# Attention on 8 cores: denominators copied out of their bank, one wait per tile ahead of the value products, and projections of the last pairs in smaller portions

**Profiler page.** One profiled execution on the slowest core, in us unless ns is written; L12 is line 12 of the kernel. 1 busy time (PEld: TensorE's weight loads), 2 busy tenths in 40 slices (PEclk: granted clock), 3 DMA queues, 4 the chain that ended last, 5 costly groups with the idle time before them and its releaser, 6 DMA issues.

```text
span 2752.3 us, 104469 instructions; the slowest of 8 cores (2733.2 to 2752.3 us)
## 1 busy us (share of the span) xinstructions
PE 2436.6 (89%) x48023; PEld 1427.6 (52%) x48107; DVE 798.7 (29%) x1257; ACT 2244.6 (82%) x2698; POOL 105.6 (4%) x112
## 2 busy tenths in 40 slices
PE   4899788999899989999999989889898988877898
PEld 2455444556555656555555555555555554443443
DVE  4566663121121212212121111111111110116665
ACT  3333566999899989999999999999999999984553
POOL 1000001000000000000000000000000020002100
PEclk9999999999999999999999999999999999998999
DMA  9420786231231232132034122312311262010101
GB/s 219 105 63 17 210 268 211 84 120 49 80 109 57 79 88 78 49 120 69 26 125 148 49 79 94 87 49 94 117 49 69 95 126 49 3 59 5 62 39 54
DMA packets 69625, 244.38 MB, mean 89 GB/s; under 512 B 21828, under 2 KB 28100, under 8 KB 52808
## 3 DMA queue, kind: packets, MB, share of 16 engines
q1 hardware_dynamic: 31496, 185.10, 19.6%
q0 software_dynamic: 36256, 52.43, 8.6%
q10 hardware_dynamic: 1440, 0.16, 0.1%
HBM read 214.61 MB, written 41.94 MB: 93 GB/s over the span
## 4 chain that ended last, share of the span: by engine, by line
PE 45%; ACT 44%; DVE 4%; issue 3%; DMA 3%; another core or an unknown queue 0%; POOL 0%; ACTq 0%; DVEq 0%; POOLq 0%
ACT Pr L1147 43%; PE PS L888 8%; PE PS L867 8%; PE PS L923 7%; PE PS L703 4%; PE PS L897 3%; PE PS L687 3%; PE PS L996 2%; PE PS L1005 2%; PE PS L986 2%; PE PS L961 1%; DMA wkq<-w_qk 1%; DVE bst L330 1%; DMA v_d<-vst 1%; PE PS L671 1%
## 5 line engine op out<-in xcount | busy, mean ns | idle before, releaser
L1147 ACT ACTIVATE Pr<-PS 128x912 bf16<-128x912 f32 x2304 | 1922.0, 971 | 91.5 <-PE PS L867 91.1
L867 PE MATMUL PS<-qT,kT 64*128 64x228 bf16 x9216 | 714.2, 262 | 135.0 <-ACT Pr L1147 127.0
L888 PE MATMUL PS<-Pr,Vp 128*32 128x228 bf16 x18432 | 753.9, 264 | 20.9 <-ACT Pr L1147 11.9
L867 PEld LDWEIGHTS PS<-qT,kT 64*128 64x128 bf16 x9216 | 322.0, 94 | 590.3 <-ACT Pr L1147 505.5
L897 PE MATMUL PS<-Pr,f 128*32 128x228 bf16 x9216 | 623.1, 259 | 5.3 <-issue 5.3
L888 PEld LDWEIGHTS PS<-Pr,Vp 128*32 128x32 bf16 x18432 | 403.4, 95 | 178.3 <-issue 147.2
L923 PE MATMUL PS<-xTg,wkq 128*32 128x512 bf16 (+1 forms) x4704 | 311.0, 371 | 22.2 <-DMA wkq<-w_qk 16.3
L486 DVE TENSOR_SCALAR kT<-PS,bqk_s 128x512 bf16<-128x512 f32 x112 | 84.1, 751 | 696.5 <-PE PS L923 696.5
L897 PEld LDWEIGHTS PS<-Pr,f 128*32 128x32 bf16 x9216 | 252.5, 98 | 8.4 <-issue 8.1
L506 DVE RECIPROCAL vd<-PS 128x228 f32<-128x228 f32 x72 | 114.0, 1583 | 198.3 <-PE PS L932 198.3
L923 PEld LDWEIGHTS PS<-xTg,wkq 128*32 128x32 bf16 x4704 | 120.9, 96 | 76.0 <-issue 31.8
(11 more groups left out here) (146 smaller groups left out, 1600.0 us busy)
## 6 DMA issues: line engine op xcount, KB each, us to landing
xTg<-xT_d SPq DMA_DIRECT2D x112, 1024.0 KB, 4.9
Vp<-x_k SPq DMA_DIRECT2D x12, 2048.0 KB, 14.7
xT_d<-xTg SPq DMA_DIRECT2D x16, 1024.0 KB, 8.5
v_d<-vst POOLq DMA_DIRECT2D x32, 512.0 KB, 6.1
Vp<-v_d POOLq DMA_DIRECT2D x32, 512.0 KB, 9.1
kT<-x_k SPq DMA_DIRECT2D x4, 2048.0 KB, 15.8
E<-x_k SPq DMA_DIRECT2D x3, 2048.0 KB, 12.9
y<-Vp SPq DMA_DIRECT2D x12, 512.0 KB, 2.6
```

The costliest lines, as they stand in the source:

```text
L867: m = e.matmul(PS[:, o:o + CW], kT[64 * h:64 * h + 64, k0:k0 + 128], qT[64 * h:64 * h + 64, qs:qs + CW], start=True, stop=True, tile_posit ...
L888: m = e.matmul(PS[32 * q:32 * q + 32, 3072:3072 + CW], Vp[:, v0 + 32 * q:v0 + 32 * q + 32], Pr[:, a:a + CW], start=(t == 0 and kb == 0), s ...
L1147: a = e.activation(out=Pr[:, 912 * (i % 6):912 * (i % 6) + 912].rearrange("p (h m) -> p h m", h=2), in_=bank(2 * (i % 3), 2).rearrange("p ...
```

**Timings so far.**

- median of three runs: 2755.75 us (2752.7 to 2804.9)
- the profiled execution: 2753.91 us, span 2752.3 us
- ScalarE busy: 2244.6 us (82%), of it 1922.0 in the 2304 exponentials of line 1147
- TensorE busy: 2436.6 us (89%), granted clock 0.984
- VectorE busy: 798.7 us (29%)
- attention, last pair (no projections): exponentials without a gap, 232 in 191.12 us
- idle of ScalarE before exponentials, long ones: 9.57, 4.11, 8.01 and 1.06, 2.90 and 1.07 us
- the same, in nearly each chunk of 32 tiles, early pairs: 0.43, 0.25 and 0.16 us
- the same, pair 4 on: 0.61 to 0.78, 0.25 and 0.16 us

**Reference program.**

```python
qk = x @ w_qk + b_qk
q, k = jnp.split(qk, 2, axis=-1)
dots = jnp.einsum('bhid,bhjd->bhij', q, k)
dots = dots + g_bias                     # [L], by key
attn = jax.nn.softmax(dots, axis=-1)
out = jnp.einsum('bhij,bhjd->bhid', attn, vg)
...
return (wout + out) @ w_out + b_out
```

**Change tried.** It has three parts. VectorE copies the denominators from bank 7 to `vd[:, 684:912]` and takes the reciprocal from there; the next unit waits for the copy (`s_dc`) in place of the reciprocal (`s_rc`). The first value product of each tile waits for that tile's exponential; before, the first tile's waited for the last of its step. In pairs 4 and later the units lie in three places a chunk, in portions of 2 and 3 contractions, in place of four with portions of up to 4.

```diff
+SLOW = (((3, 4, 5), (3, 3, 2)), ((6, 7, 8, 9), (2, 2, 2, 2)), ((10, 11, 12), (2, 3, 3)))
...
             pl = i * (4 * NCH - 1) // n
             ks, cnt = PLACES[pl % 4]
+            if p >= 4:
+
+                pl = i * 3 * NCH // n
+                pl, (ks, cnt) = (pl // 3) * 4, SLOW[pl % 3]
...
             e.wait_ge(s_dd, ci + 1)
-            e.reciprocal(out=vd[:, 456:684], in_=bank(7)[:, 0:228]).then_inc(s_rc, 1)
+            e.tensor_copy(out=vd[:, 684:912], in_=bank(7)[:, 0:228]).then_inc(s_dc, 1)
+            e.wait_ge(s_dc, ci + 1)
+            e.reciprocal(out=vd[:, 456:684], in_=vd[:, 684:912]).then_inc(s_rc, 1)
...
-                        if t == ts[0] and kb == 0 and q == 0:
-                            m._wait_ge(s_ex, TPP * p + TPC * c + ts[-1] + 1)
+                        if kb == 0 and q == 0:
+                            m._wait_ge(s_ex, i + 1)
...
                 if k == 3 and n > BPC:
-                    e.wait_ge(s_rc, n // BPC)
+                    e.wait_ge(s_dc, n // BPC)
                 for (u, c0, c1) in STEPS[n]:
                     tensor_unit(e, u, c0, c1)
```

More of the change, by code:

```diff
@@ L184, in build_program @@
         s_ud, s_ue = sem("s_ud"), sem("s_ue")
-        s_vd, s_dd, s_rc, s_nt, s_o = sem("s_vd"), sem("s_dd"), sem("s_rc"), sem("s_nt"), sem("s_o")
+        s_vd, s_dd, s_dc, s_rc, s_nt, s_o = sem("s_vd"), sem("s_dd"), sem("s_dc"), sem("s_rc"), sem("s_nt"), sem("s_o")
         s_tx = [sem("s_tx%d" % i) for i in range(3)]
```

**Forecast.** ScalarE's back-to-back exponentials were taken to bound the attention, leaving only its 91.1 us of waits to win. The terms 24 + 10 + 3 - 0.5 gave about 37 us, so 2719 us, with a range of 2700 to 2740.

**After the run.** Run time went down by 1.2%.

The kernel now takes 2724.82 us (median of four runs, 2723.02 to 2726.53) against 2755.8 before. The ratio is 0.9884, with a 95% interval of 0.9864 to 0.9904: 1.2% faster, some 32 us by the ratio and 31 by these medians. Some runs here were disturbed; ratios use the undisturbed ones alone.

The account below looks back on a forecast made before the run.

Parts of the forecast that it names:

- The pool of short idle times: ScalarE's waits for scores in the attention: of 91.1 us, some 62 us are short, up to three in a chunk.
- The term of the copy: Behind the denominators: bank free before TensorE asks; gap falls about 0.3 us in 36 early chunks, 0.5 in 27 later: 24 us.
- The term of the portions: Behind portions of four: smaller portions remove the 0.16 us idle time only from pair 4 on, about 20 times: 3 us.
- The term of the wait per tile: At the chunk's end: values wait 0.26 us for the last of three exponentials; about 50 chunks at 0.2 us: 10 us.
- Long idle times were to stay: At the start of the attention and of some pairs: about 27 us of long waits, which the change leaves.
- The forecast way to slower: Two further waits per step cost TensorE 0.05 us each even when satisfied: 70 us, perhaps 50 reaching ScalarE, 2768 us; slower: 0.03.
- not 0.5: At the end of the attention: the copy adds 0.5 us to VectorE on the path, once; off the path in each chunk.

**Why the prediction was close in its time, and off in its terms.**

The prediction was 2719 us, 37 us faster; the kernel took 2724.8 us, 31 us faster. The mechanism was right: ScalarE's exponentials set the pace of the attention, and what the change saves is idle time in front of them. The time came out closer than the terms did, and this was partly luck: they held 37 us of idle time, of which 27 went, and some 4 us came from a place that was not foreseen.

In what follows idle times are ScalarE's before exponentials, as the mean of eight cores; "short" ones are up to 1 us. A chunk is 32 tiles of keys for one block of queries, and each pair of heads has nine.

**The main cause is that bank 7 is released earlier, so that the next projection no longer waits for the reciprocal; neither of the other two parts pays measurably alone.** With the copy alone the kernel took 0.9948 of the time before (14 us less). With the copy but the release as late as before it took 1.0093 (26 us more), so moving the reciprocal's operand is not what pays. The wait per tile alone (1.0012) and the smaller portions alone (0.9974) can't be told from no change. On top of the copy the portions bring 9 us more (0.9914), and on top of both the wait per tile another 8 (0.9884). Here the two intervals overlap a little, and the short idle time, which fell from 30.2 to 22.8 us, bears it out. Added to the copy without the portions, the wait per tile brought 4 us (0.9932, which the intervals can't tell from the copy alone), and the portions then 13, so what a part brings depends on the order. Whether the wait per tile and the portions together would pay without the copy was not run. Where all three act, in pairs 4 to 6, short idle times fell from 16.1 to 1.7 us a core.

**The pool of short idle times was taken too large.** The prediction split the 91.1 us of waits on the slowest core into about 27 us of long ones, the six in the table of the page before, and some 62 us of short ones. In the timeline of that core 14 are over 1 us and make 44.3 us, and the short ones make 46.9.

**The term of the copy, 24 us, was too large.** It was sized as 36 chunks in the early pairs (0 to 3) at 0.3 us and 27 in the later ones (4 to 6) at 0.5. With the copy alone the early half held: 9.7 us of idle time went, against 11. The later half was mis-counted: only 15 of those 27 chunks have a projection behind the denominators, and 5.6 us went where 13 were forecast. The size of one idle time was read from the trace; how often it occurs was taken as "once a chunk" and should have been counted from the placement, or from the runs of exponentials in the timeline before. In pair 5 the idle times of 0.61 and 0.66 us are two chunks apart, with 38 exponentials in one run between them:

```profile
1801.40 16.70 ACT L1147 ACTIVATE Pr<-PS 128x912 bf16<-128x912 f32 x20 [0.61 <-PE PS L867]
1818.35 5.04 ACT L1147 ACTIVATE Pr<-PS 128x912 bf16<-128x912 f32 x6 [0.25 <-PE PS L867]
1823.55 31.44 ACT L1147 ACTIVATE Pr<-PS 128x912 bf16<-128x912 f32 x38 [0.16 <-PE PS L867]
1855.65 16.70 ACT L1147 ACTIVATE Pr<-PS 128x912 bf16<-128x912 f32 x20 [0.66 <-PE PS L867]
```

The copy itself took 395 ns; 0.4 us had been estimated.

**The term of the portions, 3 us, was too small,** since it priced only the 0.16 us behind portions of four. The new placement also puts a projection behind the denominators in all 27 chunks instead of 15. With the wait for the reciprocal that eats its gain (smaller portions alone): 15 waits of 0.61 us become 27 of about 0.39, and short idle time moves by 0.9 us. With the bank released early those waits are gone, and the portions take 5.1 us of idle time from these pairs (10.5 to 5.4).

**The term of the wait per tile, 10 us, was too large, by less in company than alone.** It stood for an idle time of 0.25 us at the end of about 50 chunks, of which 0.2 was to go. The wait per tile took 2.0 us of short idle time alone and 7.4 us on top of the other two parts (28.8 to 21.9 us over pairs 0 to 6, and 0.5 in pair 7). In the early pairs a second limit stands close behind it. TensorE at the end of a chunk, after the change, in pair 0:

```profile
599.35 0.31 PEld L876 LDWEIGHTS PS<-qT,kT 64*128 64x128 bf16 x8 [0.42 <-ACT Pr L1156]
...
599.85 0.12 PEld L897 LDWEIGHTS PS<-Pr,Vp 128*32 128x32 bf16 x8 [0.19 <-issue]
...
601.28 0.50 PEld L876 LDWEIGHTS PS<-qT,kT 64*128 64x128 bf16 x12 [0.42 <-issue]
601.28 0.76 PE L876 MATMUL PS<-qT,kT 64*128 64x228 bf16 x12
...
601.69 0.93 ACT L1156 ACTIVATE Pr<-PS 128x912 bf16<-128x912 f32 x1 [0.17 <-PE PS L876]
```

The last step of a chunk has the scores of two tiles but the values of three and a portion of two. TensorE needs 1.93 us for it (599.35 to 601.28) without waiting for an exponential, and gives ScalarE two exponentials, 1.65 us of work. The values no longer wait, and 0.17 us of idle time stay. In the later pairs it takes both parts. Idle time at the end of a chunk was 4.1 us there before, 3.3 with the wait per tile alone, 3.7 with the smaller portions alone, 3.4 and 3.7 when the copy was added to either, and next to none with all three. That it is the portion of 2 in place of 3 in the steps ahead that does it is argued from the timeline, not tested by itself.

**Long idle times were to stay, and nothing shows that they did not.** In the profiled executions those over 1 us went from 34.3 to 38.8 us a core, and they were 38 to 39 us in every profile with the copy. But the profiled execution of the kernel before was 6.4 us shorter than usual (mean span of the cores 2742.5 us, against 2748.9 in twelve others), and single cores range from 27.6 to 44.3 before and from 34.7 to 45.1 after. So a growth is not shown. The largest of them lie at the start of the attention and of the next pairs, where on one core of the kernel before TensorE waited twice for weights (10.6 us); others come with stops of TensorE in the middle of a row of matmuls. Against the mean of the twelve, the cores' spans fell by 32 us: short idle time fell by 27 us, where the terms had 37, and some 4 came from a place not foreseen, the time that ScalarE is busy in the exponentials (1922.1 to 1918.0 us).

**The forecast way to slower did not come.** The two further waits in each step were to cost TensorE time even when satisfied. They cost nothing that shows: the wait per tile alone took 1.0012 of the time, where the 2768 us that were named would be 1.0044. The interval reaches just past that, but the short idle times fell by 2.0 us and did not rise.

**What to carry to other kernels.**

When a slow operation reads a bank that another engine waits for, copy the operand out and release the bank behind the copy: a copy of 0.40 us in front of a reciprocal of 1.58 us made the second one free. Price such a change by the number of times that the waiting instruction is really there, not by the number of rounds; a sparse schedule can hold half of them, and a new schedule changes that number. And several small idle times in one round can hide one another's cures: the smaller portions, which could not be told from nothing alone, brought 9 us once the copy was in, and the wait per tile 8 us once both were. So try such parts together before one is dropped.

**What the runs showed of the hardware that was not expected.**

- Each idle time of ScalarE costs more than its length. Runs of 38 exponentials took 31.44 us and runs of 6 took 5.04, so 0.825 us for each and 0.09 for a start ((31.44 - 5.04) / 32, and the rest). The starts fell from about 158 to 119 a core; 39 times 0.09 is 3.5 us, and ScalarE's busy time in the exponentials fell by 4.1.
- The reciprocal of 128x228 took 1578 ns from SBUF and 1583 from PSUM, and the copy of the same block 395 ns: where the operand lies made no difference, the operation did. The Trainium skill, page "VectorE: DVE Perf Modes", section "Walkthrough: the 8-slice pipeline in each mode", says that the reciprocal is an iterative divide with a repeat count of eight. This case's trace does not show the single steps, only what the whole costs: 1183 ns more than the copy, or 5.2 ns a column. The same page, section "The TRN2 errata — SBUF-src ops pay a fixed extra latency per instruction", has (N + 151) / 0.96 ns for an fp32 addition of N columns. By that formula, an estimate, 228 columns take 395 ns; the trace agrees, with 395 ns for the copy and 396 for the multiplication of that width.
- At the end of the attention the copy and the reciprocal behind it are on the path, and there the second starts late:

```profile
2438.49 0.40 DVE L513 COPY vd<-PS 128x228 f32<-128x228 f32 x1 [0.99 <-PE PS L941]
2439.34 1.58 DVE L515 RECIPROCAL vd<-vd 128x228 f32<-128x228 f32 x1 [0.46 <-DVE vd L513]
```

  It began 0.46 us after the copy's end, where within the pairs it was 0.1 (1776.33 to 1776.43). So the change costs 0.85 us there, not 0.5. Why is open; it occurred once in 72, on each of the eight cores.
- TensorE sometimes stood still in the middle of a row of equal matmuls, waiting for nothing that the profile shows, and ScalarE was idle after it. The timeline after, pair 0:

```profile
676.66 0.10 PEld L906 LDWEIGHTS PS<-Pr,f 128*32 128x32 bf16 x2 [1.16 <-issue]
...
677.71 1.75 ACT L1156 ACTIVATE Pr<-PS 128x912 bf16<-128x912 f32 x2 [0.85 <-PE PS L876]
```

  TensorE loaded no weights for 1.16 us here, between the second and the third of four equal matmuls, and ScalarE was idle for 0.85 us. The cause stays open.
